# A residual squeeze-and-expand convolution: the Sum plane's product shared in two of four steps, one chunk's statistics on ScalarE

**Profile.** How to read it: one execution, slowest core, us unless ns; L and a number is a source line. 1 busy time by engine, 2 the same in 40 slices (tenths; PEclk the granted TensorE clock), 3 DMA queues, 4 the chain that set the end, 5 groups by cost and what they waited for, 6 DMA issues and landing times.

```text
span 1662.3 us, 39292 instructions
## 1 busy us (share of the span) xinstructions
PE 1584.6 (95%) x15360; PEld 1350.4 (81%) x15360; DVE 1191.1 (72%) x2144; ACT 816.2 (49%) x1057; POOL 1142.4 (69%) x603
## 2 busy tenths in 40 slices
PE   3599999999999999999999999999999999999997
PEld 1588889888889887889888789877888887888877
DVE  4877677777677787676777677777777777777842
ACT  1354555554555554555555455544555554555544
POOL 4766776666776666776666776656776666766667
PEclk9799999999999999999999999999999999999999
DMA  8377867767867667867667767667776677767634
GB/s 288 114 256 272 294 232 254 256 247 272 306 239 258 243 242 267 286 241 258 252 247 272 279 242 260 250 251 274 261 261 242 247 269 275 259 228 254 246 122 175
DMA packets 140615, 415.12 MB, mean 250 GB/s; under 512 B 8592, under 2 KB 8976, under 8 KB 140432
## 3 DMA queue, kind: packets, MB, share of 16 engines
q1 hardware_dynamic: 70800, 207.05, 37.0%
q10 hardware_dynamic: 69632, 205.54, 32.3%
HBM read 207.03 MB, written 205.52 MB: 248 GB/s over the span
## 4 chain that ended last, share of the span: by engine, by line
POOL 36%; issue 36%; PE 22%; DVE 3%; DMA 1%; POOLq 1%; ACT 1%; SPq 0%; ACTq 0%; DVEq 0%
POOL stage L515 21%; POOL image L507 11%; PE squeeze L255 6%; PE odd L286 6%; PE even L286 5%; POOL s_low L500 4%; PE shared L286 3%; PE shared L302 2%; DVE pieces L583 1%; DMA image<-x_dram 1%; DVE off_square L604 1%; POOLq L514 0%; DVE p_low L653 0%; SPq L201 0%; DVE planes L646 0%
## 5 line engine op out<-in xcount | busy, mean ns | idle before, releaser
L515 POOL TENSOR_TENSOR stage<-stage,image 128x784 f32<-128x784 f32 x256 | 499.5, 1951 | 246.5 <-ACT stage L418 246.5
L507 POOL TENSOR_TENSOR image<-e_kept,image 128x784 f32<-128x784 f32 x256 | 505.3, 1974 | 139.1 <-ACT e_kept L410 138.6
L583 DVE BATCH_NORM_STATS2 pieces<-image 128x6 f32<-128x392 f32 x1024 | 491.9, 554 | 9.8 <-DMA image<-x_dram 9.2
L418 ACT ACTIVATE stage<-stage,e_bias 128x784 f32<-128x784 f32 x256 | 243.3, 950 | 255.1 <-DVE stage L669 153.8
L410 ACT ACTIVATE e_kept<-shared,e_bias 128x784 f32<-128x784 f32 x256 | 234.3, 915 | 239.5 <-PE shared L302 234.0
L255 PE MATMUL squeeze<-image,wsq 128*64 128x392 f32 x2048 | 345.9, 496 | 0.0
L255 PEld LDWEIGHTS squeeze<-image,wsq 128*64 128x64 f32 x2048 | 145.6, 138 | 179.4 <-issue 179.4
L286 PE MATMUL even<-p_high,w_low 64*128 64x398 f32 x1536 | 267.8, 344 | 0.0
L286 PE MATMUL even<-p_low,w_high 64*128 64x398 f32 x1536 | 266.9, 343 | 0.0
L286 PE MATMUL even<-p_high,w_high 64*128 64x398 f32 x1536 | 265.8, 341 | 0.1
L286 PE MATMUL odd<-p_low,w_high 64*128 64x398 f32 x1536 | 265.8, 341 | 0.0
(11 more groups left out here) (63 smaller groups left out, 2069.7 us busy)
## 6 DMA issues: line engine op xcount, KB each, us to landing
image<-x_dram SPq DMA_DIRECT2D x256, 784.0 KB, 7.1
out_dram<-image ACTq DMA_DIRECT2D x128, 784.0 KB, 4.3
out_dram<-stage ACTq DMA_DIRECT2D x128, 784.0 KB, 5.8
image<-expand_w_dram SPq DMA_DIRECT2D x2, 576.0 KB, 11.4
wsq_raw<-squeeze_w_dram SPq DMA_DIRECT2D x1, 128.0 KB, 13.2
image<-expand_w_dram SPq DMA_DIRECT2D x2, 64.0 KB, 12.3
averager<-group_mean_dram SPq DMA_DIRECT2D x1, 64.0 KB, 10.1
sq_bias_raw<-squeeze_b_dram SPq DMA_DIRECT2D x2, 0.2 KB, 9.6
```

What stands on the lines that cost most here:

```text
L418: act.activation(rows_of, rows_of, ACT.Relu, bias=e_bias[:, chunk:chunk + 1]).then_inc(e3_relu, 1)
L507: pool.tensor_tensor(res, e1_kept[j % 2][:, :, :], res, ALU.add).then_inc(e1_out, 1)
L515: pool.tensor_tensor(rows_of, rows_of, x_rows, ALU.add).then_inc(e3_out, 1)
L583: dve.bn_stats(pieces[:, k, 2 * q + h, :], images[b][:, k, h, q * QC:(q + 1) * QC]).then_inc(pieces_done, 1)
```

**Starting point.**

| what | value |
|---|---|
| time, median of 3 runs (lowest, highest) | 1669.99 us (1660.36, 1672.65) |
| the profiled execution: time, span of the core | 1665.11 us, 1662.3 us |
| granted TensorE clock, mean | 0.989 of full speed |
| busy: TensorE, VectorE, ScalarE, GpSimd | 1584.6, 1191.1, 816.2, 1142.4 us |
| TensorE waits in the whole span, for relu of a 1x1 tile (L410) | 5.0 us in 17 waits |
| TensorE waits for `off_square` (L604) | 16.0 us in 10 waits |
| bn_stats (L583): 1024 of them | 491.9 us, 554 ns each |
| `off_square` (L604), `rstd` (L617), 32 of each | 52.0 us, 30.9 us |

**Computes.**

```
x: (32, 512, 56, 56) float32
v  = group_norm(x, 32 groups, eps 1e-5)             # no scale, no shift
s  = relu(squeeze_w (64x512) . v + squeeze_b)       # 1x1 convolution to 64 channels
e1 = relu(expand1x1_w (256x64) . s + expand1x1_b)
e3 = relu(conv3x3(s, expand3x3_w (256x64x3x3), padding 1) + expand3x3_b)
out = x + concatenate([e1, e3], channels)
```

**Patch.** In steps 1 and 2 of each image the Sum plane is multiplied once, into the odd banks. VectorE reads it twice from there (`base`), and writes Sum + Diff and Sum - Diff into the two row parities of the staging buffer; Upper and Lower are then multiplied alone and added in place. Steps 0 and 3 stay at five planes. The list of TensorE is ordered anew in these steps, and so are the places of the norm's two small products. The mean and variance of chunk 0 no longer come from VectorE's `bn_stats` but from two sums per band, of x shifted by one of its own elements and of its square, by ScalarE. Some small operands of the norm arithmetic are put in PSUM instead of SBUF.

```diff
--- before.py
+++ after.py
...
@@ -116,6 +117,13 @@
         mean_ps = sq_banks[1][:, QC:QC + 2 * KC].rearrange("p (k t) -> p k t", t=2)
         spread_ps = sq_banks[1][:, QC + 2 * KC:QC + 3 * KC]
         shift_ps = sq_banks[1][:, QC + 3 * KC:QC + 3 * KC + 1]
+
+
+        norm_ps = sq_banks[1][:, QC + 3 * KC + 4:QC + 9 * KC + 4].rearrange("p (n k) -> p n k", k=KC)
+        off_mean_ps, variance, r0_part, r0_miss, r0_fix = (norm_ps[:, n, :] for n in range(5))
+        act_sum = sq_banks[1][:, QC + 3 * KC + 1:QC + 3 * KC + 3]
+        act_part = sq_banks[1][:, QC + 3 * KC + 3:QC + 3 * KC + 4]
+        rstd = sq_banks[1][:, QC + 9 * KC + 4:QC + 10 * KC + 4].rearrange("p (k o) -> p k o", o=1)
 
         def pixels(banks):
...
@@ -258,28 +270,29 @@
                 last.then_inc(squeeze_done, 1)
 
             def group_means(i):
-                pe.wait_ge(channels_done, i * KC + KC)
+                pe.wait_ge(channels_done, i * CHANNEL_STEPS + CHANNEL_STEPS)
                 wait(pe, rows_done, i * QUARTERS)
                 pe.matmul(mean_ps, averager[:, :], mean_var[:, :, :], start=True, stop=True).then_inc(mean_done, 1)
 
             def group_spread(i):
-                pe.wait_ge(norm_step, i * NORM_STEPS + 3)
+                pe.wait_ge(norm_step, i * NORM_STEPS + 4)
                 pe.matmul(spread_ps, averager[:, :], off_square[:, :], start=True, stop=True).then_inc(spread_done, 1)
 
             def bias_shift(i):
-                pe.wait_ge(norm_step, i * NORM_STEPS + 12)
+                pe.wait_ge(norm_step, i * NORM_STEPS + 13)
                 for h in range(HALVES):
                     last = pe.matmul(shift_ps[h * S:(h + 1) * S], shift_terms[:, :], ones[:, :], start=True, stop=True)
                 last.then_inc(shift_done, 1)
 
-            def plane(banks, g, n, c, start, stop):
+            def plane(banks, g, n, c, start, stop, part=slice(0, 9)):
 
                 todo = []
                 for dx in range(KS):
                     tap = slice(dx * E + c * P, dx * E + (c + 1) * P)
                     todo += [(w3_high[:, n, tap], p_high[g], dx), (w3_high[:, n, tap], p_low[g], dx),
                              (w3_low[:, n, tap], p_high[g], dx)]
-                for step, (w, layout, dx) in enumerate(todo):
+                for step in range(len(todo))[part]:
+                    w, layout, dx = todo[step]
                     begin = n * RP * PW + dx
                     for h in range(HALVES):
                         half = slice(h * S, (h + 1) * S)
@@ -324,31 +337,74 @@
                 else:
                     plane(odd_banks, s // MC, LOWER, s % MC, False, True).then_inc(odd_done, 1)
 
+            def sum_plane(i, s):
+                wait(pe, odd_added, i * SUBS + s)
+                plane(odd_banks, s // MC, SUM, s % MC, True, True).then_inc(sum_done, 1)
+
+            def upper_plane(i, s, part=slice(0, 9)):
+                if part.start == 0:
+                    pe.wait_ge(p_low_done, i * SUBS + s // MC * 2 + 2)
+                    wait(pe, even_added, i * SUBS + s)
+                last = plane(even_banks, s // MC, UPPER, s % MC, True, True, part)
+                if part.stop == 9:
+                    last.then_inc(even_done, 1)
+
+            def lower_plane(i, s, part=slice(0, 9)):
+                if part.start == 0:
+                    pe.wait_ge(base_done, 2 * (i * len(FOUR) + FOUR.index(s) + 1))
+                last = plane(odd_banks, s // MC, LOWER, s % MC, True, True, part)
+                if part.stop == 9:
+                    last.then_inc(odd_done, 1)
+
+            def five(i, s):
+                tiles = list(E1_OF_SUB[s])
+                diff_plane(i, s)
+                upper_rows(i, s, 0)
+                upper_rows(i, s, 1)
+                if tiles:
+                    tile1(i, s, tiles.pop(0))
+                lower_rows(i, s, 0)
+                if tiles:
+                    tile1(i, s, tiles.pop(0))
+                lower_rows(i, s, 1)
+
+            def four(i, s):
+                tiles = E1_OF_SUB[s]
+                diff_plane(i, s)
+                sum_plane(i, s)
+                tile1(i, s, tiles[0])
+                upper_plane(i, s)
+                tile1(i, s, tiles[1])
+                lower_plane(i, s)
+
+            def four_and_norm(i, s, has_next):
+
+                tiles = E1_OF_SUB[s]
+                diff_plane(i, s)
+                if has_next:
+                    group_means(i + 1)
+                sum_plane(i, s)
+                tile1(i, s, tiles[0])
+                upper_plane(i, s, slice(0, 6))
+                if has_next:
+                    group_spread(i + 1)
+                tile1(i, s, tiles[1])
+                upper_plane(i, s, slice(6, 9))
+                lower_plane(i, s, slice(0, 3))
+                tile1(i, s, tiles[2])
+                lower_plane(i, s, slice(3, 9))
+                tile1(i, s, tiles[3])
+
             def period(m, k, has_next, has_second):
                 i, b = m * PER_LOOP + k, k % 2
-                for s in range(SUBS):
-                    tiles = list(E1_OF_SUB[s])
-                    if has_next and s == 2:
-                        group_means(i + 1)
-                    if has_next and s == SUBS - 1:
-                        bias_shift(i + 1)
-                        for n in range(QUARTERS):
-                            squeeze(i + 1, 1 - b, n)
-                    diff_plane(i, s)
-                    upper_rows(i, s, 0)
-                    if has_next and s == 2:
-                        group_spread(i + 1)
-                    if len(tiles) > 2:
-                        tile1(i, s, tiles.pop(0))
-                    upper_rows(i, s, 1)
-                    if tiles:
-                        tile1(i, s, tiles.pop(0))
-                    lower_rows(i, s, 0)
-                    if tiles:
-                        tile1(i, s, tiles.pop(0))
-                    lower_rows(i, s, 1)
-                    if tiles:
-                        tile1(i, s, tiles.pop(0))
+                five(i, 0)
+                four(i, 1)
+                four_and_norm(i, 2, has_next)
+                if has_next:
+                    bias_shift(i + 1)
+                    for n in range(QUARTERS):
+                        squeeze(i + 1, 1 - b, n)
+                five(i, 3)
 
             pe.wait_ge(consts_landed, 5 * 16)
             group_means(0)
@@ -363,8 +419,20 @@
         @block.scalar
         def _(act):
             def root(i):
-                act.wait_ge(norm_step, i * NORM_STEPS + 4)
-                act.activation(std[:, :], variance[:, :], ACT.Sqrt).then_inc(std_done, 1)
+                act.wait_ge(norm_step, i * NORM_STEPS + 5)
+                act.activation(std[:, :], variance, ACT.Sqrt).then_inc(std_done, 1)
+
+            def statistic(i, b, g, n):
+
+                order = ACT_SUMS * i + 2 * g + n
+                act.wait_ge(landed[b][g][0], (i - b) * 8 + 16)
+                if (g, n) == (0, 0):
+                    wait(act, channels_done, i * CHANNEL_STEPS)
+                wait(act, act_sums_done, order)
+
+                nowhere = planes[:, :, :, :].rearrange("p (h n) r c -> p h (n r c)", h=HALVES)
+                act.activation(nowhere, x_block(b, g, 0), (ACT.Identity, ACT.Square)[n], bias=images[b][:, 0, 0, 0:1],
+                               scale=-1.0, accum_out=act_sums[:, g, n:n + 1]).then_inc(act_sums_done, 1)
 
             def unload_squeeze(i, n):
                 q = SQUEEZE_ORDER[n]
@@ -445,9 +513,18 @@
 
                 relu3(m, k, 0, 1)
                 keep_diff(m, k, 1)
+                if has_next:
+
+                    act.wait_ge(p_low_done, i * SUBS + SUBS)
+                    if k == 0:
+                        statistic(1, 1, 0, 0)
+                        statistic(1, 1, 0, 1)
+                    statistic(i + 1, 1 - b, 1, 0)
                 store1(i, b, 0, 0)
                 relu1(i, 2)
                 store3(m, k, 0)
+                if has_next:
+                    statistic(i + 1, 1 - b, 1, 1)
                 relu3(m, k, 1, 0)
                 relu1(i, 3)
@@ -467,10 +544,14 @@
                 store1(i, b, 1, 0)
                 if has_next:
                     unload_squeeze(i + 1, 0)
+                    if has_second:
+                        statistic(i + 2, b, 0, 0)
                     unload_squeeze(i + 1, 1)
                 store1(i, b, 1, 1)
                 store3(m, k, 2)
                 if has_next:
+                    if has_second:
+                        statistic(i + 2, b, 0, 1)
                     unload_squeeze(i + 1, 2)
                     round_rows(i + 1, 0)
                     unload_squeeze(i + 1, 3)
...
@@ -577,18 +661,30 @@
             def statistics(i, b, g, k, wait_old=False):
                 dve.wait_ge(landed[b][g][k], (i - b) * 8 + 16)
                 if wait_old:
-                    wait(dve, channels_done, i * KC)
+                    wait(dve, channels_done, i * CHANNEL_STEPS)
```

(134 more changed lines are left out.)

**Outcome.** The edit cost 2.8% of the run time.

The changed kernel takes 1713.76 us (median; 1711.42 to 1715.6), the kernel before 1666.75 us: a ratio of 1.0278, 95% interval 1.0241 to 1.0315. It is 47 us slower, with 104 us of matrix products taken away. The profiled execution of the changed kernel has a span of 1710.2 us and a mean granted clock of 0.986.

A forecast was written before the change was run, and what follows sets the result against it. TensorE was taken as the bound; the 3.25 us per image freed would return as waits, netting plus 0.9 (step 1) and 0.3 (step 2), some 1.1 us per image, 35 us in all: 1705 us, range 1668 to 1738.

The forecast's parts named there:

- Step 1, VectorE's queue: Step 1: base adds and statistics delay even add, relu and unloading; TensorE waits 2.5 us, step ends 0.9 us later.
- Step 1, ScalarE's queue: Step 1: moving chunk 0's statistics to ScalarE frees VectorE only where it had idle time; no size given.
- Step 2, the tile behind the spread product: Step 2: next tile follows the spread product directly, so TensorE waits about 1.7 us for the fifth tile's unloading.
- Step 2, the last tiles: Step 2: waits near the last two tiles add some 0.3 us.
- The faster norm arithmetic: Step 2: port-free norm arithmetic shortens VectorE's chain by about 1 us but arrives behind the waits.
- The size: Whole kernel: plus 0.9 and 0.3, some 1.1 us per image, 35 us in all, giving 1705 us.
- The way to the other side: Buffers come free earlier, waits half as long (2.5 us); 0.75 us per image won, 1646 us; chance of faster 0.14.

**Why the prediction was right.**

The main cause: with the Sum plane multiplied once in steps 1 and 2, TensorE comes to the shared bank before ScalarE has unloaded it, and waits there longer than the two saved planes (3.25 us per image) lasted: 2.3 us ahead of the third Diff, 1.5 ahead of the sixth tile and 0.9 ahead of the eighth, 4.7 us per image. With Sum multiplied twice again and all else of the change kept, the kernel took 1661.86 us, 1.0003 times the kernel before (0.9983 to 1.0024), against 1713.76 us for the whole change; TensorE's waits for that unloading fell from 108 to 14 us. With the single Sum product kept, the statistics of step 1 cut to 8 columns on both engines (most of them left out) and the unloading and the even add of step 2 put earlier in their queues, the kernel took 1613.61 us, 0.9693 times the kernel before. So the loss lies in what stands ahead of the unloadings in the queues, not in the single product as such. What the same cuts would give with Sum multiplied twice was not run; in the kernel before, TensorE waited 5.0 us in all for these unloadings, so there was little there for them to win.

Point by point:

- **Step 1, VectorE's queue.** The prediction chained odd add, statistics, two base adds, statistics, even add, relu, unloading, and had the unloading end 9.9 us after the odd add began; the trace of the changed kernel shows 845.13 to 855.16, 10.0 us. The wait at the third Diff was forecast as 2.5 us and is 2.3 us in the mean of 29 images (the distance from the plane before it, less that plane's 1.63 us). Step 1 was to end 0.9 us later than before; apart from the norm's small product, which moved out of it (0.3 us), it is 0.96 us longer.
- **Step 1, ScalarE's queue.** Of the moved statistics the prediction said only that they free VectorE where it had idle time; what they add to ScalarE's queue was no term of it. For the time that held: with chunk 0 back on VectorE the kernel took 1712.79 us, the same. But ScalarE's second sum, 1.61 us and 0.18 for reading out the accumulator, stands just ahead of the same relu and ended 0.2 us before VectorE's even add let that relu start. With VectorE's two statistics blocks of step 1 cut to 8 columns, the even add came early and the relu still waited for the sum: 1700.23 us, 14 us less by the medians, hardly clear of noise. With the sums cut as well: 1658.70 us, 55 us less. Two bounds lay side by side, and the prediction saw one of them. That its number for step 1 fits all the same is luck: the bound that it left out came 0.2 us earlier than the one that it had.
- **Step 2, the tile behind the spread product.** The whole plane that used to cover the root and the unloading behind it was gone: 1.7 us of wait were forecast, 1.5 us came.
- **Step 2, the last tiles.** About 0.3 us was forecast for them. The eighth tile alone waits 0.9 us, against 0.3 before, as the even add stands behind the norm chain on VectorE. All of step 2 grew by 0.44 us, where 0.3 was forecast (the moved small product left out).
- **The faster norm arithmetic.** It does what was said: `off_square` fell from 1626 to 158 ns and `rstd` from 967 to 167, once one operand lay in PSUM. TensorE's waits for `off_square` fell from 16.0 to 0.6 us, far less than the new waits add, so it does not show in the time of the changed kernel; with Sum multiplied twice it pays for ScalarE's sums.
- **The size.** 1705 us was forecast and 1713.76 came; 1.1 us per image was forecast and 1.5 came (51.68 against 50.16). Steps 1 and 2 give 1.4 of that, step 0 another 0.1. The terms of the sum, 0.9 and 0.3, make 1.2 us and not 1.1 (38 us, 1708 us), and the waits that it names, 2.5, 1.7 and 0.3, make 4.5 us and not about 5; neither changes the reading. A part of what is missing is the clock, which no term of the sum had. In one image the third Diff, right after its wait of 2.1 us, ran like this (stretch and its length; busy time of TensorE, weight loads, VectorE, ScalarE, GpSimd, each with the instruction count; then the granted clock, the DMA share and GB/s):

```profile
843.84:852.90 9.06, 8.87 (x98) 8.42 (x96) 7.09 (x12) 6.90 (x8) 9.06 (x6) 1.00 0.63 236
852.90:855.20 2.30, 0.21 (x4) 0.00 (x0) 2.27 (x7) 2.07 (x5) 2.17 (x2) 0.96 0.94 263
855.20:858.40 3.20, 3.19 (x18) 2.82 (x18) 0.38 (x3) 0.79 (x1) 3.20 (x3) 0.50 0.99 387
858.80:862.50 3.70, 3.70 (x39) 3.44 (x38) 2.10 (x6) 0.63 (x1) 1.12 (x1) 1.00 0.64 253
```

The granted clock was 0.50, the 1.2 GHz level, and the plane took 3.28 us. In 22 of 29 images it took 1.82 us, though the wait ahead of it was about the same; in the other 7 it took 2.0 to 3.3. The mean is 2.03 us, so the clock cost about 0.2 us per image here, an estimate from these figures. (Before, the third Diff took 1.72 us; the other 0.1 is the norm's small product, which now follows it.) The Trainium skill, "TensorE: Matmul & The Clock Gate", section "The HAM clock gate", says that the reduced clock is the default state and that activity releases it; the trace agrees in this image: 1.00 in the dense stretch, 0.50 after the wait, and 1.00 again after the plane.

- **The way to the other side** was that the waits come out half as long, and it did not happen by itself; with the statistics of step 1 cut short and step 2 reordered, the kernel took 1613.61 us.

**What to carry to other kernels.**

Taking work from the busiest engine wins only as long as the others can hand back its buffers sooner: before cutting it, chain the queue of each engine up to the release of the next buffer, and compare with the shortened way. Where two engines stand ahead of the same release, clearing one shows almost nothing (14 us here, with VectorE's statistics cut) and clearing both shows the gain (55 us, with the wait at the third Diff down from 2.3 to 0.8 us). Taking one wait away can move it to the next instruction behind the same chain: with ScalarE's unloading of the fifth tile put ahead of the square root in step 2, the wait behind the spread product went (1.5 us), the two later waits grew by 1.5 us together, and the kernel took 1768.20 us instead of 1713.76, with a mean granted clock of 0.947 instead of 0.986.

**What the runs showed of the hardware.**

- In an otherwise dense stream, TensorE's granted clock fell to half behind waits of about 2 us, but not behind each of them. In the changed kernel 7 of 29 third Diffs, each behind a wait of 2.1 to 2.5 us, ran partly at the low clock. With ScalarE's unloading of the fifth tile put ahead of the square root, a wait of 1.88 us stood just ahead of the squeeze in the image read, and its 64 products took 12.42 us instead of 10.73; 19 of 29 squeezes were longer so, and 24 of 29 third Diffs. The mean clock of the launch was 0.947, and it was 54 us slower than the changed kernel, with the same sum of TensorE's waits for the unloading (107 us against 108).
- A VectorE operation on 128x4 elements with both inputs in SBUF took 1626 ns in the mean where GpSimd was at work, and 158 ns with one input in PSUM. The lines of the kernel before (L604, L615) and after (L701):

```profile
L604 DVE TENSOR_TENSOR off_square<-off_mean 128x4 f32<-128x4 f32 x32 | 52.0, 1626 | 1.1
L615 DVE TENSOR_TENSOR r_miss<-r_square,variance 128x4 f32<-128x4 f32 x32 | 5.2, 162 | 1.1
L701 DVE TENSOR_TENSOR off_square<-off_mean,squeeze 128x4 f32<-128x4 f32 x32 | 5.0, 158 | 1.1
```

  In the kernel before, 31 of the 32 `off_square` began while a GpSimd operation ran, and each of these ended about 0.02 us after the end of a GpSimd operation: 22 after the one that they began under (0.5 to 1.6 us), 9 only two GpSimd operations later (4.2 us). `r_miss`, which also has both inputs in SBUF but never began under a GpSimd operation, took 162 ns. In the changed kernel 31 of 32 began under one too and took 157 to 160 ns. The Trainium skill, "SBUF — State Buffer", section "SBUF: two separate sides", says that a VectorE operation with two SBUF inputs and a GpSimd operation that reads SBUF exclude each other for the whole instruction; these numbers agree with that.
- A sum over 1568 elements per partition by ScalarE's accumulator took 1.60 us in the mean and 0.18 us for reading it out; the four bn_stats blocks of 392 elements that it stands beside took 1.96 us on VectorE and give mean and variance at once, where ScalarE needs two sums.
